# Attention and isomorphism heads reordered: VectorE splits the first operands, the last value tile moves into the score loop

## What was changed

In the attention head DVE now makes the high parts of the first two chunks of x itself (`x_first`), then all low parts of x, and then the low part of the first weight half (`first_w_low`), which POOL made before; POOL begins with the second weight half, once `first_w_low` is there. The value products of the fifth tile leave the value steps: PE makes their first half after the scores of item 0 and the second half after those of item 1, and DVE copies them out behind item 1. The score buffers and the small statistics are allocated ahead of the split operands, so that they no longer share their memory. In the isomorphism block the first output chunk's product goes over the input chunks in its outer loop, each as soon as its own parts are there; the other three are as before.

```diff
@@ -1865,6 +1865,13 @@
 
 
 
+    ring = [b.sb(f"scores{n}", [P, 2, PADDED]) for n in range(RING - 1)]
+    ring.append(V[0:P, 4 * D:4 * D + 2 * PADDED].rearrange("p (a n) -> p a n", a=2))
+    top = b.sb("score_max", [P, ITEMS, 2])
+    ntop = b.sb("minus_max", [P, ITEMS, 2])
+    total = b.sb("prob_sum", [P, ITEMS, 2])
+    inv = b.sb("inverse_sum", [P, ITEMS, 2])
     qT = b.sb("q_columns", [128, K, Halves.WIDTH])
     kT = b.sb("k_columns", [128, K, Halves.WIDTH])
     bqs = b.sb("bq_scaled", [128, K])
@@ -1883,13 +1890,7 @@
 
     v = b.XN
 
-    ring = [b.sb(f"scores{n}", [P, 2, PADDED]) for n in range(RING - 1)]
-    ring.append(V[0:P, 4 * D:4 * D + 2 * PADDED].rearrange("p (a n) -> p a n", a=2))
     pT = b.sb("probabilities_turned", [P, 2, 2, TILES, P])
-    top = b.sb("score_max", [P, ITEMS, 2])
-    ntop = b.sb("minus_max", [P, ITEMS, 2])
-    total = b.sb("prob_sum", [P, ITEMS, 2])
-    inv = b.sb("inverse_sum", [P, ITEMS, 2])
     aT = b.sb("attended_columns", [128, K, PADDED])
     fT = kT[0:64, 0, 0:PADDED]
     bs = b.sb("batch_stats", [128, K, 2, 6])
@@ -1941,6 +1942,8 @@
                        scale=bv[:, 2, c:c + 1]).then_inc(S[tag + "_odd"], 1)
 
 
+    OWN_HIGH = 2
     CHUNKWISE, AT_ONCE = [[c] for c in range(K)], [list(range(K))]
 
     with nc.Block() as block:
@@ -1950,8 +1953,10 @@
 
         @block.gpsimd
         def _(pool):
-            for s in range(len(STEPS_IN)):
+            for s in range(1, len(STEPS_IN)):
+                if s == 1:
+                    pool.wait_ge(S["first_w_low"], 1)
                 pool.wait_ge(S["w_high"], s + 1)
                 pool.tensor_tensor(w_low[:, s % 2, :, :], raw_step(s), w_high[:, s % 2, :, :].bitcast(F32), ALU.subtract
                                    ).then_inc(S["w_low"], 1)
@@ -1971,7 +1976,21 @@
 
         @block.vector
         def _(dve):
-            parts.split_x_low(dve, b, S)
+            for x in parts.x:
+                dve.tensor_scalar(x[:, :, NODES:], b.XT[:, :, 0:x.shape[2] - NODES], 0.0, None, ALU.mult
+                                  ).then_inc(S["x_padding"], 1)
+            for k in range(OWN_HIGH):
+                dve.tensor_copy(parts.x[0][:, k, 0:NODES], b.XT[:, k, 0:NODES]).then_inc(S["x_first"], 1)
+            for k in range(K):
+                if k < OWN_HIGH:
+                    dve.wait_ge(S["x_first"], k + 1)
+                else:
+                    dve.wait_ge(S["x_high"], k + 1 - OWN_HIGH)
+                dve.tensor_tensor(parts.x[1][:, k, 0:NODES], b.XT[:, k, 0:NODES], parts.x[0][:, k, 0:NODES].bitcast(F32),
+                                  ALU.subtract).then_inc(S["x_low"], 1)
+            dve.wait_ge(S["w_high"], 1)
+            dve.tensor_tensor(w_low[:, 0, :, :], raw_step(0), w_high[:, 0, :, :].bitcast(F32), ALU.subtract
+                              ).then_inc(S["first_w_low"], 1)
 
             def last_source_tile(n):
 
@@ -1987,10 +2006,12 @@
                 dve.wait_ge(S["k"], c + 1)
                 bank = 4 * (c % 2) + 2
                 dve.tensor_copy(halves(kT[:, c, :]), PS[:, bank:bank + 2, 0:EVEN_HALF]).then_inc(S["k_out"], 1)
-            for m in range(TILES):
+            def values_out(m):
                 dve.wait_ge(S["v"], m + 1)
                 dve.tensor_copy(v[:, m, :], PS[0:P, m, :]).then_inc(S["v_out"], 1)
-            dve.memset(aT[:, :, NODES:], 0.0).then_inc(S["padding"], 1)
+            for m in range(TILES - 1):
+                values_out(m)
             for n in range(ITEMS + 2):
                 if n < ITEMS:
                     m, pair = divmod(n, PAIRS)
@@ -2009,6 +2030,9 @@
                 if n < ITEMS:
                     dve.wait_ge(S["scored"], 2 * n + 2)
                     dve.tensor_scalar(ntop[:, n, :], top[:, n, :], -1.0, None, ALU.mult).then_inc(S["ntop"], 1)
+                if n == 1:
+                    values_out(TILES - 1)
+                    dve.memset(aT[:, :, NODES:], 0.0).then_inc(S["padding"], 1)
                 if n >= 2:
                     last_source_tile(n - 2)
 
@@ -2073,7 +2097,8 @@
 
             act.wait_ge(loaded, loads)
             split_high(0)
-            parts.split_x_high(act, b, S)
+            for k in range(OWN_HIGH, K):
+                act.activation(parts.x[0][:, k, 0:NODES], b.XT[:, k, 0:NODES], ACT.Copy).then_inc(S["x_high"], 1)
             split_high(1)
             act.wait_ge(S["bq"], 1)
             for c in range(K):
@@ -2125,10 +2150,15 @@
             pe.wait_ge(loaded, loads)
             pe.wait_ge(S["x_padding"], 2)
             PASSES = ((0, 0), (1, 0), (0, 1))
+            def values(m, half, w):
+                return accumulate(pe, PS[:, m, half * HALF_D:(half + 1) * HALF_D],
+                                  [(parts.x_tile(px, k, m), w[pw][:, k, :]) for k in range(K) for px, pw in PASSES])
             for s, (matrix, half) in enumerate(STEPS_IN):
                 pe.wait_ge(S["w_high"], s + 1)
                 if s > 0:
-                    pe.wait_ge(S["w_low"], s + 1)
+                    pe.wait_ge(S["w_low"], s)
                 w = [part[:, s % 2, :, :] for part in parts.w]
                 if matrix != "v":
                     side = "qk".index(matrix)
@@ -2137,11 +2167,15 @@
                             pe.wait_ge(S[("q_out", "k_out")[side]], c - 1)
                         for n, (px, pw) in enumerate(PASSES):
                             if s == 0 and c == 0 and n == 2:
-                                pe.wait_ge(S["w_low"], 1)
+                                pe.wait_ge(S["first_w_low"], 1)
                             for k in range(K):
-                                if s == 0 and c == 0 and n < 2:
-                                    pe.wait_ge(S[("x_high", "x_low")[n]], k + 1)
+                                if s == 0 and c == 0 and n == 0:
+                                    if k < OWN_HIGH:
+                                        pe.wait_ge(S["x_first"], k + 1)
+                                    else:
+                                        pe.wait_ge(S["x_high"], k + 1 - OWN_HIGH)
+                                elif s == 0 and c == 0 and n == 1:
+                                    pe.wait_ge(S["x_low"], k + 1)
                                 for h in range(2):
                                     last = pe.matmul(PS[:, 4 * (c % 2) + 2 * side + h, 0:EVEN_HALF],
                                                      w[pw][:, k, (c % 2) * 128:(c % 2 + 1) * 128],
@@ -2152,12 +2186,12 @@
                 if half == 0:
                     pe.wait_ge(S["q_out"], K)
                     pe.wait_ge(S["k_out"], K)
-                for m in range(TILES):
-                    last = accumulate(pe, PS[:, m, half * HALF_D:(half + 1) * HALF_D],
-                                      [(parts.x_tile(px, k, m), w[pw][:, k, :]) for k in range(K) for px, pw in PASSES])
+                for m in range(TILES - 1):
+                    last = values(m, half, w)
                     if half == 1:
                         last.then_inc(S["v"], 1)
-            pe.wait_ge(S["v_out"], TILES)
+            pe.wait_ge(S["v_out"], TILES - 1)
 
             def scores(n):
                 m, pair = divmod(n, PAIRS)
@@ -2201,6 +2235,12 @@
             for n in range(ITEMS + 3):
                 if n < ITEMS:
                     scores(n)
+                if n < 2:
+                    last = values(TILES - 1, n, [part[:, n, :, :] for part in parts.w])
+                    if n == 1:
+                        last.then_inc(S["v"], 1)
+                if n == 2:
+                    pe.wait_ge(S["v_out"], TILES)
                 if 2 <= n < ITEMS + 2:
                     turn(n - 2)
                 if n >= 3:
@@ -2776,10 +2816,19 @@
                                       [(b.XN[:, m, c * 128:(c + 1) * 128], CT[:, m, h * HALF:(h + 1) * HALF])
                                        for m in range(TILES)])
                 last.then_inc(S["aggregated"], 1)
-            pe.wait_ge(S["h_low"], K)
             pe.wait_ge(S["x_padding"], 2)
             pe.wait_ge(S["w_low"], 2)
-            for c in range(K):
+            for k in range(K):
+                for px, pw in PASSES:
+                    pe.wait_ge(S[("h_high", "h_low")[px]], k + 1)
+                    for h in range(2):
+                        last = pe.matmul(PS[:, h, 0:EVEN_HALF], w1[pw][:, k, 0:128],
+                                         parts.x[px][:, k, h * HALF:h * HALF + EVEN_HALF],
+                                         start=(k == 0 and (px, pw) == PASSES[0]),
+                                         stop=(k == K - 1 and (px, pw) == PASSES[-1]))
+            last.then_inc(S["up"], 1)
+            for c in range(1, K):
                 for h in range(2):
 
                     last = accumulate(pe, PS[:, 2 * c + h, 0:EVEN_HALF],
```

## What the kernel has to compute

```python
# second block of each layer shown; x is [625, 512] float32
def attention_layer(x, l):                      # twice, l = 0, 1
    q = ((x @ Wq[l].T + bq[l]) * 64 ** -0.5).reshape(625, 8, 64)
    k = (x @ Wk[l].T).reshape(625, 8, 64)
    v = (x @ Wv[l].T).reshape(625, 8, 64)
    scores = jnp.einsum('ehd,ehd->eh', q[tgt], k[srcidx])      # 20000 edges
    m = jax.ops.segment_max(scores, tgt, num_segments=625)
    p = jnp.exp(scores - m[tgt])
    s = jax.ops.segment_sum(p, tgt, num_segments=625)
    w = p / (s[tgt] + 1e-16)
    agg = jax.ops.segment_sum(w[:, :, None] * v[srcidx], tgt, num_segments=625)
    x = _batchnorm(x + agg.reshape(625, 512) @ Wo[l].T + bo[l], g1[l], beta1[l])
    ff = jax.nn.relu(x @ W1[l].T + b1[l]) @ W2[l].T + b2[l]
    return _batchnorm(x + ff, g2[l], beta2[l])

def isomorphism(h):                             # once, near the end
    x = h + jax.ops.segment_sum(h[send], rec, num_segments=625)
    return jax.nn.relu(x @ W1 + b1) @ W2 + b2

x = x + convolutions(_layernorm(x)); x = x + ffn_threshold(_layernorm(x))
x = x + attention_layers(_layernorm(x)); x = x + ffn_sinkhorn(_layernorm(x))
x = x + relations(_layernorm(x)); x = x + ffn_top2(_layernorm(x))
x = x + isomorphism(_layernorm(x)); x = x + ffn_lora(_layernorm(x))
```

## Baseline

| | before |
|---|---|
| median of 3 runs | 1779.25 us |
| the profiled execution's own time | 1776.25 us |
| its span | 1774.4 us |
| PE busy | 1648.8 us (93%) |
| DVE busy | 907.2 us (51%) |
| ACT busy | 536.2 us (30%) |
| POOL busy | 337.1 us (19%) |
| mean granted clock of TensorE | 0.948 |

### One profiled run, no edit

The page is one execution under the profiler, slowest core; times in us unless marked ns, Lnnn a source line. Parts: engine busy times, 40 slices in busy tenths (PEclk is TensorE's granted clock), DMA queues, the critical chain, the costliest instruction groups (busy, mean ns, idle before and its releaser), DMA issues. The chain is left out here.

```text
span 1774.4 us, 22262 instructions
## 1 busy us (share of the span) xinstructions
PE 1648.8 (93%) x8872; PEld 1185.8 (67%) x8872; DVE 907.2 (51%) x2003; ACT 536.2 (30%) x929; POOL 337.1 (19%) x273
## 2 busy tenths in 40 slices
PE   8999997999999989989896899589999999998897
PEld 6767665666566667869674877477866565546784
DVE  8765677554586664651545254748331113385601
ACT  1221126544525521221652265232011211221320
POOL 0000004605124003322431244112200000322220
PEclk9999998999999989989998999679989899899899
DMA  6578786334021014212002000013040100302200
GB/s 227 212 265 290 281 292 226 121 109 148 1 80 40 0 56 164 71 44 70 1 1 95 1 2 1 0 48 125 1 134 15 35 25 0 90 1 102 95 1 29
DMA packets 44178, 155.38 MB, mean 88 GB/s; under 512 B 5894, under 2 KB 9290, under 8 KB 38716
## 3 DMA queue, kind: packets, MB, share of 16 engines
q1 hardware_dynamic: 42718, 152.44, 24.6%
q10 hardware_dynamic: 1356, 1.51, 0.4%
HBM read 141.87 MB, written 12.07 MB: 87 GB/s over the span
## 5 line engine op out<-in xcount | busy, mean ns | idle before, releaser
L463 PE MATMUL PS<-hot_src,hot_dst 128*125 128x447 bf16 (+5 forms) x1570 | 221.7, 300 | 7.2 <-DVE hot_src L282 5.8
L463 PEld LDWEIGHTS PS<-hot_src,hot_dst 128*125 128x125 bf16 x1570 | 180.4, 137 | 64.5 <-issue 20.0
L64 PE MATMUL PS<-part_w_high,part_x_high 128*128 128x512 f32 (+1 forms) x392 | 148.5, 379 | 4.3 <-DVE all_X L1483 2.3
L64 PE MATMUL PS<-part_w_low,part_x_high 128*128 128x512 f32 (+1 forms) x392 | 146.6, 374 | 0.0
L64 PE MATMUL PS<-part_w_high,part_x_low 128*128 128x512 f32 (+1 forms) x392 | 146.0, 372 | 0.0
L1564 POOL TENSOR_TENSOR part_w_low<-all_W,part_w_high 128x2048 fp32r<-128x2048 f32 x19 | 89.6, 4719 | 247.2 <-ACT part_w_high L1559 247.2
L64 PE MATMUL PS<-all_W,part_h_columns 128*125 128x512 f32 x240 | 105.2, 593 | 1.2 <-POOL part_h_columns L1046 1.2
L64 PEld LDWEIGHTS PS<-part_w_high,part_x_high 128*128 128x128 f32 x392 | 74.6, 190 | 20.0 <-issue 4.0
L280 DVE TENSOR_SCALAR hot_dst<-iota,ids 128x625 bf16<-128x625 f16 x157 | 59.7, 380 | 53.9 <-PE PS L463 53.9
L64 PE MATMUL PS<-relation_counts,part_gated 125*128 125x313 f32 x320 | 84.6, 426 | 0.0
L64 PEld LDWEIGHTS PS<-part_w_high,part_x_low 128*128 128x128 f32 x392 | 74.5, 190 | 14.0
(11 more groups left out here) (421 smaller groups left out, 3272.9 us busy)
## 6 DMA issues: line engine op xcount, KB each, us to landing
all_W<-in_basis SPq DMA_DIRECT2D x32, 2048.0 KB, 8.3
all_W<-in_L_gnn_mw SPq DMA_DIRECT2D x6, 2048.0 KB, 8.8
all_W<-in_L_ffn_W_exp SPq DMA_DIRECT2D x8, 1024.0 KB, 6.6
all_W<-in_L_ffn_experts SPq DMA_DIRECT2D x8, 1024.0 KB, 6.5
all_W<-in_lora_fc SPq DMA_DIRECT2D x8, 1024.0 KB, 8.9
mixed_dram<-all_W SPq DMA_DIRECT2D x2, 2048.0 KB, 15.2
all_W<-mixed_dram SPq DMA_DIRECT2D x2, 2048.0 KB, 8.9
late<-in_L_gnn_cw SPq DMA_DIRECT2D x3, 1024.0 KB, 5.3
```

What stands on the lines that cost most here:

```text
L64: last = pe.matmul(out, lhsT, rhs, start=(n == 0), stop=(n == len(pairs) - 1))
L463: return pe.matmul(PS[0:P, bank, at:at + end - first], hot_dst[:, slot, m * P:(m + 1) * P], hot_src[:, slot, first:end], start=(c == first ...
```

## Timing with the edit

The kernel now needs 0.95% less time.

| | before | after |
|---|---|---|
| median | 1777.35 us (1775.17 to 1779.46, 5 runs) | 1760.4 us (1757.6 to 1765.8, 5 runs) |
| the profiled execution's own time | 1776.25 us | 1760.4 us |
| its span | 1774.4 us | 1758.6 us |
| PE busy | 1648.8 us (93%) | 1648.2 us (94%) |
| DVE busy | 907.2 us | 903.6 us |

The ratio is 0.9905, with a 95% interval of 0.989 to 0.992: 16.9 us faster, 14.2 to 19.6. The forecast was 12.8 us, 1766.5 us in a range of 1761 to 1771.5, so the kernel came out faster than the range allowed, by 0.6 us. The forecast started from 1779.25 us, the median of three runs; over five runs the kernel before has 1777.35.

The account below looks back on a forecast made before the run. The end was taken as set by a chain through PE's order, so PE's idle time is what can be won: head 5, score loop 5.6, isomorphism 2.2, together 12.8 us off 1779.25, giving 1766.5 us, range 1761 to 1771.5.

Parts of the forecast that it names:

- The attention head: Start of each attention layer: PE starts about 0.65 us earlier and loses its 1.98 us wait; 2.5 us a layer, 5 in two.
- The score loop: Fifth value tile's two halves move into PE's waits for two reductions of 0.81 us: 2.8 us a layer, 5.6 in two.
- The isomorphism block: PE's 2.27 us wait for the last chunk is filled by 18 products of the first three chunks: 2.2 us.
- Nothing behind these stages would take it back: After the changed stages: nothing is bound by loads that would take the gain back.
- The way to the other side: Head: DVE becomes bottleneck, its weight split at double length; value products delay items 1 and 2; 1782 us, slower at 0.01.

## Looking back

### Why the prediction fell short

The main cause of the outcome: the change took away pauses of TensorE (PE) in the attention layers, and these had cost their own length and, beside it, time at TensorE's lower clock. In the two heads PE's idle time fell by 2.4 and 2.6 us, and its busy time, for the same 192 products each, by another 2.7 and 1.9 us. The attention heads gave 9.7 us (5.2 and 4.5), the fifth value tile in the score loop 5.7 us, the clock inside the loop 2.1 us, the isomorphism block 2.8 us, and 4.5 us of these 20.3 were lost elsewhere: 15.8 us of span, 16.9 us by the runs (14.2 to 19.6). The forecast was 12.8, and it was taken off 1779.25 us, the median of three runs, where five runs have 1777.35: 1.9 of the 6.1 us between 1766.5 and the measured 1760.4 are that.

**The attention head, forecast at 2.5 us a layer, is the step that failed.** It added up what PE waited, 1.98 us for the low parts and 0.65 us at the start, and took the clock as something that could only make this less. The waits were read rightly. VectorE's four subtractions, which make the low parts of x, took 6.80 us beside GpSimd's and take 2.96 us without them, PE starts 0.5 us earlier, its 1.98 us pause is gone. With the head's change alone, but GpSimd's subtractions put back beside VectorE, the two heads took 35.8 and 37.0 us again instead of 31.3, and the kernel 1776.34 us (ratio 0.9989) instead of 1772.34 (0.997). So the collision of the two engines is the cause of the pause, and VectorE's own high parts give the earlier start. But the first layer's head fell from 36.25 to 31.08 us, 5.2 us, twice what the waits explain, and the second's by 4.5 us. What the sum put at nothing was the same products at the higher clock: 2.7 and 1.9 us. Before, PE's first 24 products lay over 9.7 us, with the pause in their midst, and the last eight of them took 2.30 us; after, they lie over 5.25 us and the last eight take 1.45 us. The mean granted clock of the head went from 0.84 to 0.93 in the first layer and from 0.87 to 0.90 in the second. That this is not the chance of one execution is seen in the traces of all eight kernels: in the six heads with the pause the clock was last at its lower level 10.9 to 13.6 us behind the head's start, in the eight without it 4.2 to 6.4 us. Two useless products put into the pause of the kernel before made each head 1.5 us shorter, though the total (ratio 0.9996, 0.998 to 1.0012) does not show it. No time of a whole kernel confirms the clock's part in the head by itself.

On the collision, the Trainium skill says in "SBUF — State Buffer", section "SBUF: two separate sides", that VectorE and GpSimd hold their shared port pair as an exclusive lock and the loser waits for the whole instruction. The trace agrees: GpSimd's subtraction ran from 792.30 to 794.69 us before, and VectorE's first low part, released at 792.87 us and 0.81 us long alone, ended at 795.35 us.

**The score loop, forecast at 2.8 us a layer, was right, and incomplete.** The stretch of the value products ahead of the loop fell from 17.55 to 14.67 us (2.9) and from 17.51 to 14.67 (2.8), and the products fit behind the scores of the first two items, as forecast. What the sum lacked is what those products do there. In the kernel before PE pauses 1.65 and 1.71 us behind these scores. Of the 8 loops profiled with the pauses open (both loops of four kernels), TensorE's clock stayed up in one. In six it fell 2.0 to 4.2 us into the loop for 6.8 us, and these loops took 86.1 to 86.7 us; in one it fell 6.3 us into the loop for half as long, and that loop took 85.3 us. In the second layer of the kernel before, the third item's eight products took 2.45 us instead of 1.32 (the brackets hold PE's idle time before them and what ended it):

```profile
1016.34 1.32 PE L2170 MATMUL PS<-part_k_columns,part_q_columns 64*125 64x313 f32 x8 [1.65 <-DVE part_score_max L2003]
1019.37 2.45 PE L2170 MATMUL PS<-part_k_columns,part_q_columns 64*125 64x313 f32 x8 [1.71 <-DVE part_score_max L2003]
```

In all 8 loops with the pauses filled, by the value tile or by useless products, the clock stayed up and the loop took 84.1 to 84.2 us. The test by time: the head's change alone took 1772.34 us (0.997, 0.9955 to 0.9986); with three useless products added behind each of the two scores, 1767.08 us (0.9932, 0.9913 to 0.9951), each ratio against the runs of the kernel before taken with it. The kernel before had the fall in one of its two profiled loops, hence 2.1 us between the two profiles.

The Trainium skill describes such a case in "TensorE: Matmul & The Clock Gate", section "A second HAM failure mode: psum-queue depth-cycling": short idle times between groups of matmuls, repeated often, make the clock go down and up. The trace agrees in kind: the idle times are short, 1.65 and 1.71 us around 1.32 us of work. But here two of them were followed by one fall of 6.8 us, and not by a going down and up all through the loop.

**Joined, the attention parts came to more than apart.** With the head's change alone the kernel gained 5.3 us by the runs (2.5 to 8.0), although in its profile the two heads were 9.9 us shorter: its first loop met the clock's fall (86.67 us, where the profile of before had 84.15) and gave 2.5 us back. That profile is of the fastest of its ten runs, 4.9 us below their median, so the remaining 2.1 us can't be traced. With the value tile in the loop the fall did not come: both attention parts together took 1761.86 us, 16.0 us less than before (ratio 0.991, 0.9893 to 0.9927), where the head's 5.3 us by time and the value tile's 5.7 us by its stretches would have made 11.

**The isomorphism block, forecast at 2.2 us, was right in mechanism.** PE's wait of 2.27 us ahead of the first product is gone, and the stretch is 2.8 us shorter (2.5 us with this block and the value tile changed but the head as before); what beside the wait made it shorter is not settled. About 1.2 us came back at once: four products behind it took 1.91 us instead of 1.08, at the lower clock. In both kernels profiled with the new order the clock fell within 3 us of the second product's start, and in none of the six with the old, though PE waits 1.63 us ahead of that product in either. Why it does is not settled: no run tested it. The whole change and the change without this part differ by 1.5 us by their medians, which their intervals do not tell apart.

**"Nothing behind these stages would take it back" was wrong by 4.5 us, in the two profiles.** No load did it: it is busy time of PE, which fell by 6.1 us in the attention layers and by only 0.6 us over the whole execution. At the same instructions, the kernel after was 17.9 us ahead behind the second attention layer and 14.3 us ahead at the isomorphism block's start, so 3.6 us went in between, and 1.2 us more in the products just named; 0.4 us it was ahead before the first head. In the stretch that lost 3.6 us the clock was at its lower level from 1102 to 1153 us without a break, where the kernel before had it from 1120 to 1168 us with one; over the whole execution it was there for 191 us after and 185 us before. The six other kernels run the same instructions in that stretch, and their profiles took from 3.1 us less to 2.9 us more there than the profile of before. The change without the isomorphism part had the same unbroken 51 us and lost 2.9 us. Which of this follows from the change and which from chance stays open.

The way to the other side that was named, VectorE as the head's new bottleneck, did not appear: its low part of the weights (1.22 us, forecast 1.25) was ready 0.05 us before PE's first product that reads them.

### What to carry to other kernels

A pause of TensorE can cost more than its length: look at the granted clock behind it, and at how long the same matmul takes on either side. Where a wait can't be removed, work that has to be done anyway is worth moving into it even if PE is busy 93% of the span, above all when two short pauses stand close together. VectorE's subtractions (0.80 us each alone) took 2.48 and 2.95 us where one of GpSimd's (2.39 and 2.58 us) had begun before them; let the one that TensorE waits for go first.

### What the runs showed of the hardware

Behind some 15 us of unbroken matmuls and a pause of 0.78 us, two pauses of 1.65 and 1.71 us with 1.32 us of matmuls between them were followed by TensorE's lower clock in 7 of 8 profiled loops, and in none of 8 where work lay in the pauses. In the profile with the head's change alone the fall cost 2.5 us (86.67 against 84.15 us), more than either pause. Useless matmuls in those pauses made the kernel faster: 1767.08 us (ratio 0.9932) against 1772.34 (0.997). A pause of about 2 us in a head's first products went with a clock that reached its higher level for good only 10.9 to 13.6 us behind the head's start, instead of 4.2 to 6.4. The stretch between the attention layers and the isomorphism block, the same instructions in all eight kernels, took from 3.1 us less to 3.6 us more than in the profile of before, with the lower clock in other places.
